# Softmax weights applied to the normalised rows in float32r, then one product with Wvo

### Which function is being tuned?

```python
# enc_input: (4, 512, 128); 4 heads, each a stack of 4 layers
for l in range(L):
    xn = _layernorm(x, g[l], b[l])
    q = xn @ wq[l] + bq_[l]
    k = xn @ wk[l] + bk_[l]
    v = xn @ wv[l] + bv_[l]
    scores = jnp.einsum('bqd,bkd->bqk', q, k) * scale
    scores = jnp.where(mask3 == 0, NEG_INF, scores)
    a = jax.nn.softmax(scores, axis=-1)
    o = jnp.einsum('bqk,bkd->bqd', a, v) @ wo[l] + bo_[l]
    x = x + o
...
# then the mean over the heads, a norm, one self-attention without weights,
# and a mixture of 16 experts
```

### What was edited?

- P times values is now (P z) Wvo. The transposed product u = z^T P^T is accumulated over the four key blocks (`weigh`), as three float32r products of 512 columns a block: high z with high P, high z with low P, low z with high P. It is copied to SBUF by ScalarE (`us`), and four float32 products with Wvo (a column added to it gives the row sums) give the output (`outputs`). The product z Wvo and its copy are gone, as is the float32 copy of z^T in SBUF.
- High P: a second exp on ScalarE with a float32r output. Low P: a subtraction on GpSimd (128x512, four a unit). High z: a copy on VectorE. Low z: a subtraction on GpSimd (128x512, one a unit). The low part of z^T is now subtracted from PSUM.
- The order of the steps is another on each engine. On VectorE, z and the statistics come ahead of the maxima, and the update of X last. The projection to t moves from the end of a step to behind the first scores of the next.
- The loop over pairs is written out in Python, with plain indices; G and Wvo have two buffers. The folding of weights and the turning of expert weights use the freed PSUM bank of `u`.

```diff
-            def times_values(u, kc):
+            def weigh(u, kc):
 
                 g, b, n = u
-                at_least(pe, exp_done, NC * n + kc + 1)
+                pe.wait_ge(pl_ready, NC * n + kc + 1)
...
-                for c in range(NC):
-                    mm = pe.matmul(OB[c // 2][:, c % 2, :], prob[kc][:, c * P:(c + 1) * P],
-                                   val[b][:, kc, :], start=(kc == 0 and c % 2 == 0), stop=(kc == NC - 1),
-                                   skip_group_check=True)
-                mm.then_inc(av_done, 1)
+                i = n % NZ
+                o = UB[n % 2][:, :]
+                pe.matmul(o, zrh[i][:, kc, :], ph[kc][:, :], start=(kc == 0), stop=False)
+                pe.matmul(o, zrh[i][:, kc, :], pl[kc][:, :], start=False, stop=False)
+                pe.matmul(o, zrl[i][:, kc, :], ph[kc][:, :], start=False, stop=(kc == NC - 1)).then_inc(weighed, 1)
+
+            def outputs(u):
+
+                g, b, n = u
+                pe.wait_ge(u_copied, n + 1)
+                at_least(pe, x_updated, n)
+                for c in range(NC):
+                    mm = pe.matmul(OA[c // 2][:, c % 2, :], us[:, c * P:(c + 1) * P], wvo[g % 2][:, :],
+                                   start=True, stop=True)
+                mm.then_inc(o_ready, 1)
...
-            def values(u):
-                g, b, n = u
-                at_least(pe, zt_copied, n + 1)
-                at_least(pe, w_ready, g + 1)
-                for c in range(NC):
-                    mm = pe.matmul(XB[:, c * P:(c + 1) * P], zT[b][:, c * P:(c + 1) * P], wvo[:, :],
-                                   start=True, stop=True)
-                mm.then_inc(v_ready, 1)
...
# TensorE, one step
+            def step(s):
+                last, now, nxt, nxt2 = (unit(s + a) for a in (-1, 0, 1, 2))
+                if last: weigh(last, 2)
                 if now: scores(now, 0)
-                if last: times_values(last, 2)
+                if nxt: project(nxt)
+                if now: scores(now, 1)
+                if last: weigh(last, 3)
                 if nxt: rough_scores(nxt, 0)
...
                 if nxt: rough_scores(nxt, 1)
-                if last: times_values(last, 3)
+                if now: scores(now, 2)
                 if nxt: rough_scores(nxt, 2)
                 if nxt: rough_scores(nxt, 3)
...
+                if now: weigh(now, 0)
...
+                if nxt2: turn_z(nxt2)
                 if nxt: inject(nxt)
+                if last: outputs(last)
...
                 if now: scores(now, 3)
-                if now: times_values(now, 0)
-                if now: times_values(now, 1)
-                if nxt2: project(nxt2)
+                if now: weigh(now, 1)
...
# ScalarE
-                act.activation(prob[kc][:, :], SC[kc % 2][:, :], ACT.Exp,
-                               bias=key_bias[:, b * NC + kc:b * NC + kc + 1]).then_inc(exp_done, 1)
+                act.activation(prob[kc][:, :], SC[kc % 2][:, :], ACT.Exp, bias=bias)
+                act.activation(ph[kc][:, :], SC[kc % 2][:, :], ACT.Exp, bias=bias).then_inc(exp_done, 1)
...
+                    act.copy(us[:, :], UB[last[2] % 2][:, :]).then_inc(u_copied, 1)
...
-                    act.copy(zT[nxt2[1]][:, :], XB[:, :]).then_inc(zt_copied, 1)
...
-                    act.copy(val[nxt2[1]][:, :, 0:P], XB[:, :].rearrange("p (c d) -> p c d", c=NC)).then_inc(v_copied, 1)
...
# VectorE
+            def normal_z(u):
...
+                for c in range(NC):
+                    ins = dve.tensor_scalar(z[i][:, c, 1:P], X[:, g % H, b, c * P + 1:(c + 1) * P],
+                                            mv[i][:, c, 0:1], rstd[i][:, c:c + 1], ALU.subtract, ALU.mult)
+                ins.then_inc(z_ready, 1)
...
+                dve.tensor_copy(zrh[n % NZ][:, :, :], z[i][:, :, :]).then_inc(zrh_ready, 1)
...
+            def step(s):
...
+                if nxt3: normal_z(nxt3)
...
                 if nxt4:
                     row_stats(X[:, nxt4[0] % H, nxt4[1], :], nxt4[2], nxt4[1] % 2)
...
+                if nxt:
+                    for c in range(NC):
+                        maxima(nxt, c)
+                if nxt2:
+                    dve.wait_ge(zhi_ready, nxt2[2] + 1)
+                    dve.tensor_tensor(zl[nxt2[1]][:, :], XB[:, :], zh[nxt2[1]][:, :].bitcast(F32),
+                                      ALU.subtract).then_inc(zlo_ready, 1)
+                if nxt:
+                    dve.wait_ge(row_ready, nxt[2] + 1)
+                    t = nxt[1] % 2
+                    dve.scalar_tensor_tensor(out=tl[t][:, :], in0=TB[:, :], scalar=some_key[:, nxt[1]:nxt[1] + 1],
+                                             in1=th[t][:, :].bitcast(F32), op0=ALU.mult, op1=ALU.subtract).then_inc(tl_ready, 1)
...
+                if last: update(last)
...
# GpSimd
+            def low_weights_of(u, kc):
+
+                g, b, n = u
+                pool.wait_ge(exp_done, NC * n + kc + 1)
+                pool.tensor_tensor(pl[kc][:, :], prob[kc][:, :], ph[kc][:, :].bitcast(F32),
+                                   ALU.subtract).then_inc(pl_ready, 1)
+
+            def low_rows(u):
+
+                g, b, n = u
+                pool.wait_ge(zrh_ready, n + 1)
+                pool.tensor_tensor(zrl[n % NZ][:, :, :], z[b % 2][:, :, :], zrh[n % NZ][:, :, :].bitcast(F32),
+                                   ALU.subtract).then_inc(zrl_ready, 1)
...
+            def step(s):
+                last, now, nxt3, nxt4 = (unit(s + a) for a in (-1, 0, 3, 4))
+                if last: low_weights_of(last, 3)
+                if now: low_weights_of(now, 0)
                 if nxt4:
                     normaliser(nxt4[2], nxt4[1] % 2, eps_in)
+                if now: low_weights_of(now, 1)
...
+                if nxt3: low_rows(nxt3)
+                if now: low_weights_of(now, 2)
```

More of the change, by code:

```diff
@@ L43 @@
 NU = NG * B
+NZ = 5
 CAP = int(1.2 * B * S / E)
@@ L101, in tower @@
         XB = bank[5]
+        UB = bank[6:8]
         OB = [t[:, 0:258].rearrange("p (c d) -> p c d", c=2) for t in bank[6:8]]
-        EW = [XB, XB, bank[2], bank[3]]
+        OA = [t[:, 0:258].rearrange("p (c d) -> p c d", c=2) for t in SA]
         EMB = [bank[i] for i in (1, 2, 6, 7)]
@@ L120, in tower @@
         mask_i = sb("mask_i", [NT, P], I32)
-        mask_b = sb("mask_b", [P, B * S], I32)
+        val_all = sb("val", [P, B * NC * (P + 1)])
+        val = [val_all[:, i * NC * (P + 1):(i + 1) * NC * (P + 1)].rearrange("p (c d) -> p c d", c=NC) for i in range(B)]
+        mask_b = val_all[:, 0:B * S].bitcast(I32)
         key_mask = sb("key_mask", [P, B, S])
@@ L145, in tower @@
         w_til = sb("w_til", [P, 3, P])
-        g_hi = sb("g_hi", [P, P], F32R)
-        g_lo = sb("g_lo", [P, P], F32R)
-        wvo = sb("wvo", [P, P])
+        g_hi = [sb(f"g_hi{i}", [P, P], F32R) for i in range(2)]
+        g_lo = [sb(f"g_lo{i}", [P, P], F32R) for i in range(2)]
+        wvo = [sb(f"wvo{i}", [P, P + 1]) for i in range(2)]
         stats = [sb(f"stats{i}", [P, NC, 6]) for i in range(2)]
@@ L154, in tower @@
         z = [sb(f"z{i}", [P, NC, P]) for i in range(2)]
-        zT = [sb(f"zT{i}", [P, S]) for i in range(4)]
+        zrh = [sb(f"zrh{i}", [P, NC, P], F32R) for i in range(NZ)]
+        zrl = [sb(f"zrl{i}", [P, NC, P], F32R) for i in range(NZ)]
+        zT = [wave[:, i, :] for i in range(4)]
         zh = [sb(f"zh{i}", [P, S], F32R) for i in range(4)]
@@ L159, in tower @@
         tl = [sb(f"tl{i}", [P, S], F32R) for i in range(2)]
-        val = [sb(f"val{i}", [P, NC, P + 1]) for i in range(4)]
         mcol = sb("mcol", [P, NC], BF16)
         prob = [sb(f"prob{i}", [P, S]) for i in range(NC)]
+        ph = [sb(f"ph{i}", [P, S], F32R) for i in range(NC)]
+        pl = [sb(f"pl{i}", [P, S], F32R) for i in range(NC)]
+        us = sb("us", [P, S])
         rsum = sb("rsum", [P, NC])
-        h0 = sb("h0", [P, B, S])
         h1 = sb("h1", [P, NT, P])
@@ L189, in tower @@
         el = sb("el", [P, E, P], F32R)
-        xg = [sb(f"xg{i}", [P, 4, P]) for i in range(2)]
+        xg = z
         acc = [sb(f"acc{i}", [P, P]) for i in range(2)]
@@ L229, in tower, with unit, pair_to_fold, experts_to_turn @@
         pool_chain = sem("pool_chain")
[L230 to L247, removed]
+        def unit(n):
+            return (n // B, n % B, n) if 0 <= n < NU else None
+        def pair_to_fold(s, j):
+            g = s // B
+            return g + 1 if s % B == j and 0 <= g < NG - 1 else None
+        def experts_to_turn(s):
+            g = s // B
+            return g - 1 if s % B == 2 and 1 <= g <= 4 else None
         def at_least(eng, s, n):
-            if not isinstance(n, int) or n > 0:
+            if n > 0:
                 eng.wait_ge(s, n)
[L254 to L259, removed]
         def run_steps(step):
             def run(eng):
[L264 to L272, removed]
+                for s in range(-B, NU + 1):
+                    step(s)
             return run
@@ L302, in load_pair @@
```

(156 more changed lines are left out.)

252 lines of the change are left out of this document (111 added, 141 removed).

### What did one profiled run look like?

How to read it: one execution, slowest core, us unless ns; L and a number is a source line. 1 busy time by engine, 2 the same in 40 slices (tenths; PEclk the granted TensorE clock), 3 DMA queues, 4 the chain that set the end, 5 groups by cost and what they waited for, 6 DMA issues and landing times.

```text
span 791.8 us, 17078 instructions
## 1 busy us (share of the span) xinstructions
PE 767.9 (97%) x5035; PEld 653.5 (83%) x5035; DVE 601.4 (76%) x2251; ACT 439.4 (55%) x783; POOL 141.6 (18%) x275
## 2 busy tenths in 40 slices
PE   4899999999999999999999999999999999989998
PEld 3688888888888888888888888888888888867886
DVE  7978777777777777777777777777777778886896
ACT  2365555555555555555556555555555555556752
POOL 4132211111111111111111111111111108131000
PEclk9999999999999999999999999999999999999999
DMA  6210000000000000000000000000000000000000
GB/s 195 87 47 14 2 15 0 13 0 13 0 13 0 13 0 13 0 13 0 13 0 13 0 13 0 13 0 10 3 1 13 0 0 1 1 1 1 15 20 20
DMA packets 14694, 11.49 MB, mean 15 GB/s; under 512 B 1648, under 2 KB 12464, under 8 KB 14512
## 3 DMA queue, kind: packets, MB, share of 16 engines
q1 hardware_dynamic: 14432, 10.71, 4.4%
q10 hardware_dynamic: 240, 0.52, 0.2%
HBM read 7.02 MB, written 1.05 MB: 10 GB/s over the span
## 4 chain that ended last, share of the span: by engine, by line
PE 89%; DVE 9%; issue 1%; POOL 1%; ACT 0%; DMA 0%; SPq 0%; DVEq 0%
PE bank L369 27%; PE bank L398 9%; PE bank L382 8%; PE bank L358 7%; PE bank L356 7%; PE bank L357 7%; PE bank L390 3%; PE bank L416 2%; PE bank L583 2%; PE bank L584 2%; PE bank L407 2%; PE bank L409 2%; PE bank L408 2%; PE bank L585 2%; PE bank L427 1%; DVE stats L854 1%
## 5 line engine op out<-in xcount | busy, mean ns | idle before, releaser
L369 PEld LDWEIGHTS bank<-val,prob 128*128 128x128 f32 x2048 | 257.9, 191 | 14.1 <-ACT prob L642 0.3
L848 DVE CUSTOM_DVE_ANT_0 bank<-bank,key_mask 128x512 f32<-128x512 f32 x256 | 173.9, 709 | 119.3 <-PE bank L382 119.0
L369 PE MATMUL bank<-val,prob 128*128 128x129 f32 x2048 | 259.3, 275 | 0.0
L642 ACT ACTIVATE prob<-bank,key_bias 128x512 f32<-128x512 f32 x256 | 175.9, 687 | 103.7 <-PE bank L358 94.6
L382 PE MATMUL bank<-zh,th 128*128 128x512 f32 x256 | 117.0, 487 | 1.5 <-ACT th L681 0.8
L356 PE MATMUL bank<-th,zh 128*128 128x512 f32 x256 | 108.8, 425 | 0.0
L681 ACT ACTIVATE th<-bank,some_key 128x512 fp32r<-128x512 f32 x64 | 44.0, 688 | 111.5 <-PE bank L409 111.5
L358 PE MATMUL bank<-th,zl 128*128 128x512 f32 x256 | 101.0, 395 | 0.0
L357 PE MATMUL bank<-tl,zh 128*128 128x512 f32 x256 | 100.6, 393 | 0.0
L1139 POOL TENSOR_TENSOR veps<-mv,eps_in 128x4 f32<-128x4 f32 x64 | 13.0, 203 | 461.4 <-DVE mv L859 461.4
L398 PE MATMUL bank<-wvo,zT 128*128 128x128 f32 x512 | 76.0, 293 | 1.2 <-ACT zT L660 1.2
(11 more groups left out here) (163 smaller groups left out, 1043.0 us busy)
## 6 DMA issues: line engine op xcount, KB each, us to landing
X<-X SPq DMA_DIRECT2D x4, 768.0 KB, 3.8
mask_b<-in_mask_BS_i SPq DMA_DIRECT2D x1, 1024.0 KB, 4.5
w_raw<-in_L_tok_Wq SPq DMA_DIRECT2D x16, 64.0 KB
w_raw<-in_L_tok_Wk SPq DMA_DIRECT2D x16, 64.0 KB
w_raw<-in_L_tok_Wv SPq DMA_DIRECT2D x16, 64.0 KB
w_raw<-in_L_tok_Wo SPq DMA_DIRECT2D x16, 64.0 KB
out_h<-acc_out SPq DMA_DIRECT2D x16, 64.0 KB, 1.5
ids_b<-in_x ACTq DMA_DIRECT2D x1, 256.0 KB, 3.4
```

The source lines that it names most:

```text
L369: mm = pe.matmul(OB[c // 2][:, c % 2, :], prob[kc][:, c * P:(c + 1) * P], val[b][:, kc, :], start=(kc == 0 and c % 2 == 0), stop=(kc == NC ...
L642: act.activation(prob[kc][:, :], SC[kc % 2][:, :], ACT.Exp, bias=key_bias[:, b * NC + kc:b * NC + kc + 1]).then_inc(exp_done, 1)
L848: dve.tensor_tensor_reduce(out=sa, in0=sa, in1=key_mask[:, b, :], scale=1.0, scalar=-3e38, op0=ALU.add, op1=ALU.max, accum_out=mcol[:, c:c ...
```

### How fast was the old version?

| what | before |
|---|---|
| median of 3 runs | 794.98 us |
| the profiled execution's span | 791.8 us |
| PE (TensorE matmul) busy | 767.9 us, 97% |
| DVE (VectorE) busy | 601.4 us, 76% |
| ACT (ScalarE) busy | 439.4 us, 55% |
| POOL (GpSimd) busy | 141.6 us, 18% |
| chain that ended last | PE 89%, DVE 9%, issue 1%, POOL 1% |
| one exp of 128x512 (L642, ACT), x256 | mean 687 ns |
| one rough maximum of 128x512 (L848, DVE), x256 | mean 709 ns |
| granted TensorE clock | 90% or more in all 40 slices |

### What did the forecast say?

TensorE bounds the loop before; after, a ring closing each step gives 9.4 to 9.7 us a unit, saving 20 to 35 us, and one VectorE-GpSimd collision makes it 10.3 us, 20 us more: 815 us, range 762 to 880.

### Did it help?

Change in run time: +9.0%.

The changed kernel takes 868.22 us, the median of 4 runs (863.82 to 877.73), against 794.94 us before: ratio 1.0904, 95% interval 1.0869 to 1.0939. It is 73 us slower.

A forecast was written before the change was run, and what follows sets the result against it.

The forecast's parts named there:

- The main cause: VectorE's z and its copy, SBUF to SBUF, wait for GpSimd's subtractions one by one; z had taken 4.59 us, not 1.11 us.
- The total for collisions: One meeting of GpSimd's subtraction with VectorE's z and copy a unit adds 1.3 us before the maxima; 20 us more in all.
- The sum: Loop time a unit: 9.4 to 9.7 us without collisions, 10.3 us with one, against 9.96 us before.
- 0.3 us of slack: On VectorE ahead of the maxima: some 0.3 us of a collision's 1.3 us would cost nothing.
- the unit without collisions: One unit of the pair loop takes 9.4 to 9.7 us, so about 20 to 35 us are saved.
- A ring: Closing each step: low t, first scores, exps, high t, rough scores, maxima, injection, row, low t; 9.4 to 9.7 us.
- TensorE's work fell: On TensorE, 12 float32r products (2.8 us) replace 32 instructions (3.96 us): about 1.2 us less a unit.
- The strongest case for the other side: VectorE's z falls into gaps of GpSimd's work: unit 9.5 us, kernel 765 us; chance of any faster result 0.38.

### Why the prediction failed in size, though not in direction

The forecast was 815 us, 20 us slower, with a range to 880 us; the kernel took 868.22 us against 794.94 us, 73 us slower.

**The main cause was named.** The prediction said that VectorE's normalised rows z and their copy, which read and write SBUF alone, wait while GpSimd does a 128x512 subtraction. They do. With GpSimd as busy as in the changed kernel (220 against 216 us in 300) but computing powers of 128x5 elements, and TensorE's work kept, z went from 2.0 to 2.2 us, where it was held, to 1.11 us, the copy from 1.4 to 1.5 us to 0.43 us, a unit from 11.19 to 10.18 us and the kernel from 868.2 to 813.9 us. That is 54 of the 73 us. With GpSimd's work for the weights left out altogether the unit was 10.18 us too, so it is not latency.

The Trainium skill, "SBUF — State Buffer", section "Who interferes with whom", says that VectorE and GpSimd share a pair of ports as an exclusive lock, taken by VectorE's two-port modes, and that a VectorE instruction with two SBUF inputs meets a GpSimd instruction that reads SBUF. The waits of z and copy agree with that, if they run in such a mode, which no row names, and so does the update of X, with one operand in PSUM, which takes 1.13 us in either kernel. It also agrees that z and copy written as another instruction with two SBUF operands still waited (2.08 and 1.67 us, 886.4 us in all). The page also says that the engine that issues first holds the pair for the whole instruction. The power did not show that: z, which started 0.14 us behind it, ran in 1.11 us beside it.

**The total for collisions came out right, by luck.** The sum had one collision in each unit, with 0.3 us of slack, for 0.6 to 0.9 us a unit (10.3 against 9.4 to 9.7 us). The collisions cost 54.3 us, 0.85 us for each of 64 units, but not in that way. In the later part of the loop three units in four meet one subtraction, and with the clock's share taken out by filling the gap, they take 10.1, 10.1 and 10.5 us, against 9.9, 9.9 and 10.5 us without collisions: 0 to 0.2 us each, so the slack was 0.8 us or more. The cost sits in the fourth, where both z and the copy are held: 11.85 against 10.3 us, and 11.8 to 13.1 us with the clock. There TensorE stands still for 1.55 us, and its granted clock then reads 0.50 (1.2 GHz) in three successive microseconds, with 0.98 and 0.81 in those beside them. With that gap filled by repeated matmuls the kernel took 852.5 us, so about 15 us were the clock's, a term that the sum did not have. Before the change TensorE was never idle in the loop and the clock never fell there (1.00 from 90 to 640 us), so no row of before showed this price.

**The step that failed most was the unit without collisions.** A ring of projection, high t, rough scores, maxima, injection, row and low t was summed to 9.4 to 9.7 us a unit against 9.96 us before, so that 20 to 35 us would be saved ahead of any collision. With the collisions taken away nothing was saved: 813.9 us, and 797.2 us, 2.6 us more than before, with GpSimd's work for the weights left out too. The loop alone went from 10.25 to 10.18 us a unit. (Both are means with the folding of weights, which adds to two units in four; units without it went from 9.95 and 10.03 us to 9.87 us.) Two things had been wrong. TensorE's work fell by 0.8 us a unit, not 1.2 us: the 32 instructions of the old value product cost 3.56 us of its time, not 3.96 us. And of these 0.8 us it gave back nearly all in one place, where it waits for VectorE's first two maxima before it can make the last rough score. The chain view of one unit with no GpSimd work for the weights shows it (the pieces of the unit that are not shown are all TensorE's):

```profile
413.04 0.36 PE bank L398
413.40 0.03 issue
413.43 0.02 DVEq L853
413.45 0.08 issue
413.53 0.70 DVE bank L855
414.23 0.06 DVE mcol L855
414.29 0.59 DVE bank L855
414.88 0.07 DVE mcol L855
414.96 0.04 issue
415.00 0.50 PE bank L398
```

From 413.40 to 415.00 us the chain is VectorE's (1.6 us); TensorE has 0.9 us of products to do meanwhile, three of the scores and one rough score. So about 0.7 us a unit are lost there. Before the change the same stretch held the value products (8 instructions, 0.89 us) and the turning of z (0.44 us) between the rough scores, and the chain of a unit in the middle of the loop was TensorE's alone. So it was the new order of TensorE's steps that left the maxima uncovered; no run changed that order by itself, so this cause is read from the chains and not tested. Exps, high t and low t, which closed the ring that was summed, are not on the chain. That the projection sat in that ring was a small part: put back to its old place, it gave 6.0 us (813.9 to 807.9 us).

**The ends were not in the sum at all.** They cost about 20 us. The first projection waits for low z, which VectorE now makes behind the second unit's z, the masks and statistics (at 32.04 us, at 25.73 us before), and the first low t comes 5.4 us later. At the end GpSimd's head sums stand ahead of the subtractions that the last products wait for: without GpSimd's work for the weights another 16.7 us went (813.9 to 797.2 us), with two of three head additions left out 8.7 us (805.2 us).

**The whole.** Of the 73 us, 54.3 went with the bulk data on GpSimd (waits and clock), 16.7 more with its place in the last units, and 2.6 us were left (797.17 against 794.61 us): 5.4 us of a later start and about 2 us at the end, less some 4 us of gain in the loop. Against the forecast of 20 us the 53 us missing are nearly all in two terms: 20 to 35 us of saving that did not come, and some 20 us at the ends, which had been put at nothing. The strongest case for the other side, 765 us, needed a unit of 9.5 us; no run came below 10.09 us as a mean, or below 9.7 us in a unit of the steady loop.

### What carries over to other kernels?

Work moved to an idle engine is not free if it moves data that another engine reads at the same time: ahead of a bulk GpSimd instruction on SBUF, look at which VectorE instructions have all operands in SBUF and lie beside it, and count up to one whole instruction of wait for each meeting. One such wait a step may vanish in slack, here it cost 0 to 0.2 us, while two in one step cost 1.5 us and more and starve the next engine; so count them step by step, not as a mean. When the busiest engine is relieved, walk through its new order and ask at each instruction whether what it waits for has had the time; here one such place took back 0.7 of the 0.8 us saved. Take what a group of pipelined instructions costs from start to next start, not from its busy time. And read the first and last steps of a pipeline apart from its steady part, since an engine that gained work in the loop may already have other work there.

### What did the runs show of the hardware?

- VectorE's z (SBUF to SBUF, 1.11 us alone) mostly took 2.0 to 2.2 us beside one 128x512 subtraction on GpSimd and 1.11 us beside a power of 128x5 that kept GpSimd busy for 1.17 us. The copy took 0.43 us when it started 0.16 us ahead of the subtraction, 1.4 to 1.5 us when it started behind it. Statistics (0.86 us), low t (0.74 us) and the update of X (1.13 us) were not lengthened where they lay beside a subtraction, 38, 51 and 19 times in the changed kernel.
- A gap of 1.55 us on a TensorE that had been busy was followed by a granted clock of 0.50 for three microseconds and more. One matmul done seven times in 16 such places, 96 matmuls of useless work, made the kernel 15.7 us faster.
- A power of 128x5 elements takes GpSimd 1.17 to 1.19 us, nearly as long as the subtraction of 128x512 elements (1.30 us).
- Sixteen float32 instructions that the timeline lists with 1.98 us as a group hold TensorE for 1.78 us.
